# Writing a normalization's rows on ScalarE with a scale and a bias in place of VectorE, in a fused macaron kernel

## The chip, the cores and the metric

The kernel runs on one core of a Trainium2 chip, and one execution is the whole program: two macaron layers on an input of 8 batches of 512 tokens by 128 channels. The metric is the device time of one execution in microseconds (us), as the median of several runs. Engines are named as the profile names them: PE is TensorE (PEld its weight loads), DVE is VectorE, ACT is ScalarE, POOL is GpSimd, SP is SyncE.

## The reference, cut to what matters

```python
def _layernorm(x, axis=-1, eps=1e-05):
    m = jnp.mean(x, axis=axis, keepdims=True)
    v = jnp.var(x, axis=axis, keepdims=True)
    return (x - m) / jnp.sqrt(v + eps)
...
x = x + 0.5 * _L0_ffn_ref(_layernorm(x, axis=-1), ...)   # router + 8 experts, top 2, capacity 80
x = x + _L0_attn_ref(_layernorm(x, axis=-1), ...)        # latent attention, 16 heads, causal
x = x + 0.5 * _L0_ffn_ref(_layernorm(x, axis=-1), ...)   # the same experts again
x = x + 0.5 * _L1_ffn_ref(_layernorm(x, axis=-1), ...)   # channel mixing with the token before
x = x + _L1_attn_ref(_layernorm(x, axis=-1), ...)        # attention, 16 heads, block mask
x = x + 0.5 * _L1_ffn_ref(_layernorm(x, axis=-1), ...)
```

Every one of the six steps normalizes the rows of each of the eight batches, so there are 48 normalizations of 512 rows by 128 channels.

## The kernel before, in words

The residual stream of all eight batches stays in SBUF (`xs`, one tile of 128 partitions by 4 row tiles by 128 channels for each batch). Two attention layers of eight batches with 16 heads each make 256 heads. They form the backbone of the main loop: for each head `n` there are three ticks, `b` = 0, 1, 2, which hold the score blocks 512 wide, 256+128 wide and 384 wide.

In a tick each engine does its part of the backbone first:

- PE multiplies queries by keys for head `n + 8` (`by_query`, for the row maxima) and keys by queries for head `n` (`by_key`). Both use two PSUM banks in turn, so `by_query` of a tick waits until DVE has read the bank of two ticks before, and `by_key` until ACT has.
- DVE takes row maxima of the `by_query` block (`maxima`, L1124, tile `qmax`).
- ACT writes the exponentials of the `by_key` block (`weights`, L903, tile `prob`).
- POOL zeroes the masked corner of those exponentials (`hide`, L797).

Everything else is laid into the ticks by a plan that is computed before any engine's code is emitted: a list of steps for each tick, in one order for all engines, where `("next",)` moves to the next tick. Each engine walks the same plan and emits the steps it has a function for in its `side` table, after its backbone part of that tick. Each engine's instruction queue is in order, so a step that waits holds back what that engine has behind it. On ACT the copies `max_rows` (tile `mrow`) and `take_outputs` (tile `pvs`) follow the side steps of a tick with `b` = 2. A prologue (one plan entry without a head) does the first expert block, without any backbone beside it.

One normalization is three steps of that plan, two ticks apart: `("stats")`, `("apply")`, `("turn")`.

- `stats` on DVE (`norm_stats`): four `bn_stats` (L957), four `bn_aggr` (L960, tile `mv` with mean and variance side by side), one addition of epsilon (L962, tile `veps`), with waits of DVE on itself between them (`link`). On POOL the same step is `norm_rstd` (L759): `veps` to the power -0.5, tile `rstd`.
- `apply` on DVE (`norm_apply`, L972): four `tensor_scalar` of 128x128, subtract the mean and multiply by `rstd`, tile `xn`.
- `turn` on PE (L1170): four transposes of `xn`, which wait for the last of the four, and on ACT the copy of the result out of PSUM (L817 or L824, tile `xt`), from which the next products start.

There are three sets of these tiles (`d` = 0, 1 for the experts and the mixing of the two batches of a pair, `d` = 2 for the attention). What follows a turn: for `d` = 2 the steps `q`, `v`, `k` (PE products with `aq`, `av`, `ak`; ACT first parts L878 and values L884; DVE residues L1078); for `d` = 0, 1 either the router's products (`h1`, L832) or the mixing (`mix` on DVE, L1085 and L1087). The steps `xd` are ACT copies of the dispatched rows (L817, tile `xd`) for which the experts' first products (tiles `xd`, `ew_sb`) wait.

```python
def norm(d, l, i):
    return [("stats", d, l, i), NEXT, NEXT, ("apply", d, l, i), NEXT, NEXT, ("turn", d, l), NEXT]
```

Of the kernel before, what the change touches and what calls it, by code (L numbers as in the profile page):

```python
# [10 lines left out]
ALU = mybir.AluOpType  # L11
ACT = mybir.ActivationFunctionType
AX = mybir.AxisListType

P = 128
B, T, C = 8, 512, 128
NT = T // P
# [11 lines left out]
PAIR = 2  # L29
# [28 lines left out]
COL_EB1, COL_RB1, COL_RB2 = 0, E * NC, E * NC + NC  # L58
# [5 lines left out]
def macaron(nc, x, dq, uq, dkv, uk, uv, wo0, rw1, rb1, rw2, rb2, rw3, rb3, ew1, eb1, ew2, eb2,  # L64
            wq, bq, wk, bk, wv, bv, wo, bo, att_scale, w_r, w_k, w_v, mu_r, mu_k, out):
    ctx = ExitStack()
    with ctx:
        def sb(name, shape, dt=F32):
            return ctx.enter_context(nc.sbuf_tensor(name, shape, dt))

        def sem(name):
            s = ctx.enter_context(nc.semaphore(name))
            sems.append(s)
            return s

        def sem_ring(name, n):
            return [sem(f"{name}_{i}") for i in range(n)]
# [10 lines left out]
        bias = sb("bias", [P, BIASES])  # L88
# [23 lines left out]
        xs = [sb(f"x{i}", [P, NT, C]) for i in range(GROUP)]  # L112

        LNS = PAIR + 1
        rows = [sb(f"xn{d}", [P, NT, ROW if d < PAIR else C]) for d in range(LNS)]
        xn = [t[:, :, 0:C] for t in rows]
        xt = [sb(f"xt{d}", [P, 1 + T]) for d in range(LNS)]
        stats = [sb(f"stats{d}", [P, NT, 6]) for d in range(LNS)]
        mv = [sb(f"mv{d}", [P, NT, 2]) for d in range(LNS)]
        veps = [sb(f"veps{d}", [P, NT]) for d in range(LNS)]  # L120
        rstd = [sb(f"rstd{d}", [P, NT]) for d in range(LNS)]

        work = sb("work", [P, NT * SLOTS_B])
        dispt = [sb(f"dispt{s}", [P, SC, T]) for s in range(PAIR)]
        xd = sb("xd", [P, PAIR, SLOTS_B])
# [328 lines left out]
        EXPERTS_LN = ((0, 1, 2, 3, 4, 6, 7, 9), (0, 1, 2, 3, 5, 6, 8, 10))  # L454
# [175 lines left out]
        dve_chain = sem("dve_chain")  # L630
        ln_var = sem_ring("ln_var", LNS)
        ln_rstd = sem_ring("ln_rstd", LNS)
        ln_xn = sem_ring("ln_xn", LNS)
        ex_in = sem_ring("ex_in", PAIR)
        ex_out = sem_ring("ex_out", PAIR)
# [2 lines left out]
        sends = sem_ring("sends", PAIR)  # L638
# [9 lines left out]
        q_parts = sem("q_parts")  # L648
        k_parts = sem("k_parts")
# [21 lines left out]
        SENDS = 16 * TOPK * NT  # L671
# [29 lines left out]
        with nc.Block() as block:  # L701
# [53 lines left out]
            @block.gpsimd  # L755
            def _(pool):
                def norm_rstd(d, l, i):
                    pool.wait_ge(ln_var[d], l + 1)
                    pool.tensor_tensor(rstd[d][:, :], veps[d][:, :], half[:, :], ALU.pow).then_inc(ln_rstd[d], 1)  # L759

                def send(m, s, k, t):
                    if k == 0 and t == 0:
                        pool.wait_ge(rows_in[s], m + 1)
                        if m:
                            pool.wait_ge(fetched[s], 16 * m)
                    pool.indirect_dma_start(out=sent[s], out_offset=bass.IndirectOffsetOnAxis(ap=to_row[s][:, k, t:t + 1], axis=0),  # L766
                                            in_=rows[s][:, t, :], in_offset=None, bounds_check=SLOTS_B - 1,
                                            oob_is_err=False).then_inc(sends[s], 16)

                def split(a, step, parts, res, mid, done):  # L770
                    pool.wait_ge(*took(step, a))
                    pool.tensor_copy(parts[1][:, :], res).then_inc(mid, 1)
                    pool.wait_ge(mid, a + 1)
                    pool.tensor_tensor(parts[2][:, :], res, parts[1][:, :], ALU.subtract).then_inc(done, 1)

                def split_max(u):

                    pool.wait_ge(sq_use, FULL * (u + 1))
                    if u >= 2:
                        pool.wait_ge(mt_mm, u - 1)  # L780
                    top_m, r, part = qmax[:, u % 2, :, :], qmr[:, u % 2, :, :], qmp[:, u % 2, :, :, :]
                    pool.tensor_copy(part[:, :, 0, :], top_m).then_inc(max_hi, 1)
                    pool.wait_ge(max_hi, u + 1)
                    pool.tensor_tensor(r, top_m, part[:, :, 0, :], ALU.subtract).then_inc(max_res, 1)
                    pool.wait_ge(max_res, u + 1)
                    pool.tensor_copy(part[:, :, 1, :], r).then_inc(max_mid, 1)
                    pool.wait_ge(max_mid, u + 1)
                    pool.tensor_tensor(part[:, :, 2, :], r, part[:, :, 1, :], ALU.subtract).then_inc(max_parts, 1)

                def hide(k, b):  # L790

                    pool.wait_ge(ex, NB * k + b + 1)
                    v, blocks_of = prob[:, k % PRING, PROB_AT[b]:PROB_AT[b] + P], []
                    if b == 1:
                        v = prob[:, k % PRING, PROB_AT[b]:PROB_AT[b] + 2 * 256].rearrange("p (i q) -> p i q", i=2)[:, :, 0:P]
                        blocks_of = [[0, 2]]
                    pool.affine_select(out=v, in_=v, compare_op=ALU.is_ge, fill=0.0, base=0, pattern=blocks_of + [[1, P]],  # L797
                                       channel_multiplier=-1).then_inc(cut, 1)

                side = {"stats": norm_rstd, "send": send,  # L800
                        "q": lambda a: split(a, "q", qpart, qres, q_mid, q_parts),
                        "k": lambda a: split(a, "k", kpart, kres, k_mid, k_parts)}
                for n, b, steps in plan:
                    if n is not None:
                        if b == 0 and (u := starts(n, MAX_AT)) is not None:
                            split_max(u)
                        if 0 <= n < HEADS:
                            hide(n, b)
                    for step in steps:
                        if step[0] in side:  # L810
                            side[step[0]](*step[1:])

            @block.scalar
            def _(act):
                def copy_step(dst, src, *step):
                    act.wait_ge(*full(*step))
                    act.activation(dst, src, ACT.Copy).then_inc(taken[nth[step] % 2], 1)  # L817

                def norm_turned(d, l):
                    b = room("turn", d, l)  # L820
# [8 lines left out]
                def hidden(name, dst, col):  # L829
                    def step(m, s, c):  # L830
                        act.wait_ge(*full(name, m, s, c))
                        act.activation(dst(m, s)[:, c, :], bank(room(name, m, s, c)), ACT.Relu,  # L832
                                       bias=bias[:, col + c:col + c + 1]).then_inc(taken[nth[name, m, s, c] % 2], 1)
                    return step
# [82 lines left out]
                def max_rows(u):  # L917
                    act.wait_ge(mt_mm, u + 1)
                    if u:
                        act.wait_ge(max_in[(u - 1) % 2], 16 * ((u - 1) // 2 + 1))  # L920
                    act.activation(mrow[:, :], max_rows_ps, ACT.Copy).then_inc(mt_sb, 1)

                side = {"turn": norm_turned, "h1": hidden("h1", h1_of, COL_RB1), "h2": hidden("h2", h2_of, COL_RB2),
                        "lg": lambda m, s: copy_step(lg_of(m, s), bank(room("lg", m, s)), "lg", m, s), "exp": exponentials,
                        "xd": slots_turned, "f1": expert_in, "f2": expert_out, "eo": outputs_turned,
                        "q": first_part("q", qpart, COL_BQ, q_hi), "k": first_part("k", kpart, COL_BK, k_hi), "v": values,
# [15 lines left out]
            def _(dve):  # L942
# [6 lines left out]
                def link(ins):  # L949
                    note(ins)  # L950
                    dve.wait_ge(dve_chain, chain[0])

                def norm_stats(d, l, i):
                    if d < PAIR and l in [EXPERTS_LN[d][m] for m in FIRST_EXPERTS]:
                        dve.wait_ge(x_in[i], 16)
                    for t in range(NT):
                        ins = dve.bn_stats(stats[d][:, t, :], xs[i][:, t, :])  # L957
                    link(ins)
                    for t in range(NT):
                        ins = dve.bn_aggr(mv[d][:, t, :], stats[d][:, t, :])  # L960
                    link(ins)
                    dve.tensor_scalar(veps[d][:, :], mv[d][:, :, 1], EPS, None, ALU.add).then_inc(ln_var[d], 1)  # L962

                def norm_apply(d, l, i):
                    dve.wait_ge(ln_rstd[d], l + 1)
                    if d == PAIR and l:
                        dve.wait_ge(q_parts, l)
                        dve.wait_ge(k_parts, l)
                    if d < PAIR and l - 1 in EXPERTS_LN[d]:
                        dve.wait_ge(sends[d], SENDS * (EXPERTS_LN[d].index(l - 1) + 1))  # L970
                    for t in range(NT):
                        ins = dve.tensor_scalar(xn[d][:, t, :], xs[i][:, t, :], mv[d][:, t, 0:1], rstd[d][:, t:t + 1],  # L972
                                                ALU.subtract, ALU.mult)
                    ins.then_inc(ln_xn[d], 1)

                def stamp(m):

# [150 lines left out]
                def normalize(u):  # L1128
# [4 lines left out]
                    if h == 0 and a and layer_of(a - 1):  # L1133
# [2 lines left out]
                                      rden[:, u % 2, :, :].unsqueeze(3).broadcast_to([P, NT, UNIT, HD]),  # L1136
                                      ALU.mult).then_inc(y_sb, 1)

                side = {"stats": norm_stats, "apply": norm_apply, "lgt": choose, "find": find, "mark": mark, "pos": places, "weights": weights, "xd": slot_owners, "dt": matrix_chunk,
                        "f1": expert_in, "f2": expert_out,  # L1140
                        "comb": lambda m, s: add_step(PAIR * EXPERTS_PAIR[m] + s, "comb", m, s),
                        "q": residue("q", q_hi, qpart, qres, COL_BQ, q_parts),
# [266 lines left out]
```

## Time and profile before

| what | value |
|---|---|
| median of 3 runs | 1556.97 us (1553.31 to 1564.46) |
| profiled execution, its own time | 1561.93 us |
| its span, first to last instruction | 1560.2 us |
| busy share PE / DVE / ACT / POOL | 85% / 60% / 46% / 36% |

The span is measured inside the profiled execution; its own time has 1.7 us around the span. That execution lies 5.0 us above the median of the runs and within their spread. Busy shares are of the span. The chain of waits follows the work that ended last back to the start, at each step to what released it. In the tables of groups a row reads: line, engine, operation, what it writes and reads, shapes, how many | busy us in total, mean ns of one | us that the engine sat idle just before them, and what ended that.

### The profile page before, as it was taken

To read this page: it belongs to the slowest core of one execution; us is meant where nothing else is said; L and a number is where in the kernel's file an instruction comes from. 1 tells how busy PE (TensorE), PEld (TensorE's weight loads), DVE (VectorE), ACT (ScalarE), POOL (GpSimd) and SP (SyncE) were. 2 spreads that over 40 slices of the span, in tenths; PEclk is the share of its full clock that TensorE was granted. 3 is DMA by queue.
4 is the path that set the end of the run, shared out by engine and by line. 5 is a ranking of instruction groups with operands and counts; after the bars stand their busy time and mean duration, and the time that the engine had idled before them with its cause. 6 is when DMAs were issued, how large, how long until landed. Compare 5 with 4: busy or idle time off the path is not lost.

```text
span 1560.2 us, 25567 instructions
## 1 busy us (share of the span) xinstructions
PE 1326.6 (85%) x8280; PEld 752.5 (48%) x8280; DVE 931.0 (60%) x3688; ACT 711.2 (46%) x1491; POOL 559.7 (36%) x1287
## 2 busy tenths in 40 slices
PE   1878488999999999889999999799998798887885
PEld 1336334654466447544574457443664365433442
DVE  6113254765577547665667556844767477786772
ACT  1222124554455445454455444554546364554553
POOL 1121113442344245343444334333544333334331
PEclk9988788999999999999999999999999999998888
DMA  7000201112020202021121102020211102022000
GB/s 222 17 25 7 73 28 46 47 31 65 14 87 12 82 9 77 20 63 34 35 66 61 34 13 87 11 82 5 64 36 45 52 21 73 19 79 74 23 16 14
DMA packets 49194, 72.97 MB, mean 47 GB/s; under 512 B 7113, under 2 KB 40796, under 8 KB 44454
## 3 DMA queue, kind: packets, MB, share of 16 engines
q1 hardware_dynamic: 41398, 61.72, 13.2%
q10 hardware_dynamic: 3568, 6.22, 1.3%
q0 software_dynamic: 4096, 3.40, 0.8%
q8 instruction: 67, 1.10, 0.3%
q14 instruction: 65, 0.53, 0.1%
HBM read 51.76 MB, written 24.36 MB: 49 GB/s over the span
## 4 chain that ended last, share of the span: by engine, by line
PE 63%; DVE 20%; issue 5%; DMA 3%; ACT 3%; POOL 3%; SPq 1%; POOLq 0%; DVEq 0%; ACTq 0%
PE ps L1158 58%; DVE ps L1124 7%; DVE xn L972 2%; PE ps L1170 2%; DVE stats L957 2%; DMA krep<-k_out 2%; PE ps L1359 1%; DVE dispt L1087 1%; PE ps L1348 1%; DVE mv L960 1%; DVE qmax L1124 1%; POOL sent L766 1%; DMA k_out<-kparts 1%; DVE x L1098 1%; DVE dispt L1095 1%
## 5 line engine op out<-in xcount | busy, mean ns | idle before, releaser
L1124 DVE CUSTOM_DVE_ANT_0 ps<-ps,mask 128x512 f32<-128x512 f32 (+3 forms) x1024 | 487.8, 510 | 316.9 <-PE ps L1158 313.7
L903 ACT ACTIVATE prob<-ps 128x384 f32<-128x384 f32 (+1 forms) x768 | 396.0, 525 | 385.9 <-PE ps L1158 381.8
L797 POOL TENSOR_SCALAR_AFFINE_SELECT prob<-prob 128x128 f32<-128x128 f32 (+1 forms) x768 | 268.9, 355 | 619.9 <-ACT prob L903 615.6
L1158 PE MATMUL ps<-krep,qrep 96*128 96x512 bf16 (+3 forms) x1024 | 284.4, 320 | 101.4 <-DVE qmax L1124 75.5
L1158 PE MATMUL ps<-qrep,krep 99*128 99x512 bf16 (+3 forms) x1024 | 280.2, 316 | 3.8 <-ACT prob L903 3.1
L1158 PEld LDWEIGHTS ps<-krep,qrep 96*128 96x128 bf16 x1024 | 96.1, 100 | 347.6 <-DVE qmax L1124 207.4
L1158 PE MATMUL ps<-dispt,rw_sb 128*128 128x512 f32 x480 | 215.9, 594 | 1.6 <-ACT dispt L832 1.6
L1158 PE MATMUL ps<-prob,vaug 128*9 128x512 f32 (+3 forms) x2048 | 182.3, 453 | 0.6 <-POOL prob L797 0.6
L766 POOL DMA_INDIRECT sent<-xn,to_row x128 | 127.5, 996 | 92.5 <-DVE to_row L1025 51.1
L1124 DVE DVE_READ_ACCUMULATOR2_ANT qmax<- 128x1 f32 x1024 | 144.0, 141 | 0.0
L1158 PEld LDWEIGHTS ps<-dispt,rw_sb 128*128 128x128 f32 x480 | 89.3, 190 | 96.7 <-issue 91.1
L832 ACT ACTIVATE work<-ps,bias 128x512 f32<-128x512 f32 x60 | 41.2, 687 | 164.9 <-PE ps L1158 164.9
L759 POOL TENSOR_TENSOR rstd<-veps,half 128x4 f32<-128x4 f32 x48 | 49.0, 1020 | 172.4 <-DVE veps L962 172.4
L1158 PEld LDWEIGHTS ps<-qrep,krep 99*128 99x128 bf16 x1024 | 92.9, 102 | 32.5 <-ACT prob L903 14.2
L1158 PE MATMUL ps<-xd,ew_sb 128*128 128x160 f32 x512 | 95.3, 323 | 3.1 <-DVE xt L1078 2.0
L1158 PEld LDWEIGHTS ps<-xd,ew_sb 128*128 128x128 f32 x512 | 81.9, 204 | 11.5 <-DVE xt L1078 2.8
L1158 PE MATMUL ps<-hx,ew_sb 128*128 128x160 f32 x512 | 82.8, 305 | 1.9 <-ACT hx L852 0.8
L1158 PE MATMUL ps<-xt,rw_sb 128*128 128x512 f32 x128 | 78.7, 715 | 1.8 <-ACT xt L817 1.6
L1158 PEld LDWEIGHTS ps<-hx,ew_sb 128*128 128x128 f32 x512 | 74.3, 192 | 11.8 <-issue 6.8
L1158 PEld LDWEIGHTS ps<-hx,dispt 128*128 128x128 f32 x640 | 74.0, 193 | 4.6 <-ACT hx L867 1.9
L1158 PE MATMUL ps<-hx,dispt 128*128 128x128 f32 x640 | 74.6, 276 | 1.5 <-ACT hx L870 1.5
L1158 PEld LDWEIGHTS ps<-prob,vaug 128*9 128x9 f32 x2048 | 37.8, 90 | 60.8 <-issue 35.3
(163 smaller groups left out, 1499.2 us busy)
## 6 DMA issues: line engine op xcount, KB each, us to landing
qrep<-q_out SPq DMA_DIRECT2D x96, 192.0 KB
krep<-k_out SPq DMA_DIRECT2D x96, 192.0 KB
q_out<-qparts SPq DMA_DIRECT2D x16, 384.0 KB, 2.5
k_out<-kparts SPq DMA_DIRECT2D x16, 384.0 KB, 2.5
dispt<-sent SPq DMA_DIRECT2D x16, 342.5 KB, 3.2
ew_sb<-L_ffn_eW ACTq DMA_DIRECT2D x1, 2048.0 KB, 13.0
x<-L_attn_x SPq DMA_DIRECT2D x8, 256.0 KB, 4.9
sent<-xn,to_row POOLq DMA_INDIRECT x128
```

Of the source, the lines that this page charges most:

```text
L759: pool.tensor_tensor(rstd[d][:, :], veps[d][:, :], half[:, :], ALU.pow).then_inc(ln_rstd[d], 1)
L766: pool.indirect_dma_start(out=sent[s], out_offset=bass.IndirectOffsetOnAxis(ap=to_row[s][:, k, t:t + 1], axis=0), in_=rows[s][:, t, :], in ...
L797: pool.affine_select(out=v, in_=v, compare_op=ALU.is_ge, fill=0.0, base=0, pattern=blocks_of + [[1, P]], channel_multiplier=-1).then_inc(c ...
L832: act.activation(dst(m, s)[:, c, :], bank(room(name, m, s, c)), ACT.Relu, bias=bias[:, col + c:col + c + 1]).then_inc(taken[nth[name, m, s ...
L903: act.activation(prob[:, k % PRING, PROB_AT[b]:PROB_TO[b]], bank(B0 + score_bank(k, b), 0, width(b)), ACT.Exp).then_inc(ex, 1)
L957: ins = dve.bn_stats(stats[d][:, t, :], xs[i][:, t, :])
L960: ins = dve.bn_aggr(mv[d][:, t, :], stats[d][:, t, :])
L972: ins = dve.tensor_scalar(xn[d][:, t, :], xs[i][:, t, :], mv[d][:, t, 0:1], rstd[d][:, t:t + 1], ALU.subtract, ALU.mult)
L1087: dve.scalar_tensor_tensor(dst, xdiff[s], bias[:, col:col + 1], xt[s][:, 0:T], ALU.mult, ALU.add).then_inc(mix[s], 1)
L1124: ins = dve.tensor_tensor_reduce(out=v, in0=v, in1=mask[:, T - size:T], scale=1.0, scalar=LOWEST, op0=ALU.add, op1=ALU.max, accum_out=qmax ...
L1158: return pe.matmul(o, left, right, start=start, stop=stop, skip_group_check=True)
L1170: ins = pe.transpose(bank(b, to * P, (to + 1) * P), src[:, t, :], ident[:, :])
```

## The change

DVE no longer writes the rows. The step `apply` moves from DVE's table to ACT's: four ACT `Identity` activations of 128x128, each with a per-row scale (`rstd`) and a per-row bias (`shift`). DVE negates the mean in place in `stats`, between the aggregation and the addition of epsilon, with a wait on itself. POOL, behind the power, waits for its own power and multiplies the negated mean by `rstd` into the new tile `shift`, with a new semaphore for which `apply` waits. The other waits of `apply` move along unchanged, as does the place of the step in the plan.

```diff
+        shift = [sb(f"shift{d}", [P, NT]) for d in range(LNS)]
...
                     pool.tensor_tensor(rstd[d][:, :], veps[d][:, :], half[:, :], ALU.pow).then_inc(ln_rstd[d], 1)
+                    pool.wait_ge(ln_rstd[d], l + 1)
+                    pool.tensor_tensor(shift[d][:, :], mv[d][:, :, 0], rstd[d][:, :], ALU.mult).then_inc(ln_shift[d], 1)
...
+                def norm_apply(d, l, i):
+                    act.wait_ge(ln_shift[d], l + 1)
...
+                    for t in range(NT):
+                        ins = act.activation(xn[d][:, t, :], xs[i][:, t, :], ACT.Identity, scale=rstd[d][:, t:t + 1],
+                                             bias=shift[d][:, t:t + 1])
+                    ins.then_inc(ln_xn[d], 1)
...
                     link(ins)
+                    link(dve.tensor_scalar(mv[d][:, :, 0], mv[d][:, :, 0], -1.0, None, ALU.mult))
                     dve.tensor_scalar(veps[d][:, :], mv[d][:, :, 1], EPS, None, ALU.add).then_inc(ln_var[d], 1)
-
-                def norm_apply(d, l, i):
-                    dve.wait_ge(ln_rstd[d], l + 1)
...
-                    for t in range(NT):
-                        ins = dve.tensor_scalar(xn[d][:, t, :], xs[i][:, t, :], mv[d][:, t, 0:1], rstd[d][:, t:t + 1],
-                                                ALU.subtract, ALU.mult)
-                    ins.then_inc(ln_xn[d], 1)
```

## Rows read from the trace of the kernel before

**Rows 1.** The page: busy time by engine, chain that ended last by engine and line

```profile
PE 1326.6 (85%) x8280; PEld 752.5 (48%) x8280; DVE 931.0 (60%) x3688; ACT 711.2 (46%) x1491; POOL 559.7 (36%) x1287
...
PE 63%; DVE 20%; issue 5%; DMA 3%; ACT 3%; POOL 3%; SPq 1%; POOLq 0%; DVEq 0%; ACTq 0%
PE ps L1158 58%; DVE ps L1124 7%; DVE xn L972 2%; PE ps L1170 2%; DVE stats L957 2%; DMA krep<-k_out 2%; PE ps L1359 1%; DVE dispt L1087 1%; PE ps L1348 1%; DVE mv L960 1%; DVE qmax L1124 1%; POOL sent L766 1%; DMA k_out<-kparts 1%; DVE x L1098 1%; DVE dispt L1095 1%
```

**Rows 2.** Waits, whole span: waiter <- releaser: us in total, times, longest

```profile
PE ps L1158 <- DVE qmax L1124: 75.5, 73, 2.5
...
PEld ps L1170 <- DVE xn L972: 37.1, 21, 7.9
```

**Rows 3.** Groups by line and shape on DVE and POOL, whole span

```profile
L972 DVE TENSOR_SCALAR xn<-x,mv,rstd 128x128 f32<-128x128 f32 x192 | 57.0, 357 | 5.8 <-POOL rstd L759 5.7
...
L962 DVE TENSOR_SCALAR veps<-mv 128x4 f32<-128x4 f32 x48 | 8.1, 170 | 1.6
...
L759 POOL TENSOR_TENSOR rstd<-veps,half 128x4 f32<-128x4 f32 x48 | 49.0, 1020 | 172.4 <-DVE veps L962 172.4
...
L784 POOL TENSOR_TENSOR qmr<-qmax,qmp 128x16 f32<-128x16 f32 x64 | 14.5, 226 | 5.4
```

**Rows 4.** Groups by line and shape on ACT, whole span

```profile
L852 ACT ACTIVATE hx<-ps,bias 128x160 f32<-128x160 f32 x128 | 43.4, 392 | 13.5 <-PE ps L1158 12.8
L832 ACT ACTIVATE work<-ps,bias 128x512 f32<-128x512 f32 x60 | 41.2, 687 | 164.9 <-PE ps L1158 164.9
...
L817 ACT ACTIVATE xt<-ps 128x512 f32<-128x512 f32 x40 | 23.9, 598 | 66.8 <-PE ps L1170 66.7
...
L892 ACT ACTIVATE dispt<-dispt 128x512 f32<-128x512 f32 x16 | 10.1, 630 | 0.5
...
L817 ACT ACTIVATE xd<-ps 128x128 f32<-128x128 f32 x16 | 4.4, 276 | 0.0
...
L409 ACT ACT_TABLE_LOAD x1 | 1.3, 1283 | 17.2 <-PE ps L381 17.2
```

**Rows 5.** Timeline of one normalization, 333 to 339 us: start us, us, engine

```profile
335.05 0.17 DVE L962 TENSOR_SCALAR veps<-mv 128x4 f32<-128x4 f32 x1
...
336.38 1.28 DVE L972 TENSOR_SCALAR xn<-x,mv,rstd 128x128 f32<-128x128 f32 x4
...
335.30 1.04 POOL L759 TENSOR_TENSOR rstd<-veps,half 128x4 f32<-128x4 f32 x1 [1.08 <-DVE veps L962]
...
335.08 0.49 ACT L903 ACTIVATE prob<-ps 128x384 f32<-128x384 f32 x1 [0.70 <-PE ps L1158]
335.46 0.59 ACT L915 ACTIVATE pvs<-ps 128x512 f32<-128x512 f32 x1
336.62 0.98 ACT L903 ACTIVATE prob<-ps 128x512 f32<-128x512 f32 x2 [0.56 <-PE ps L1158]
...
337.71 0.66 PE L1170 MATMUL ps<-ident,xn 128*128 128x128 f32 x4 [0.78 <-DVE xn L972]
```

**Rows 6.** Timeline just behind it, 338 to 347 us, ACT and DVE

```profile
341.90 0.74 DVE L1078 SCALAR_TENSOR_TENSOR xn<-ps,zcol,qparts 128x512 f32<-128x512 f32 x1
...
340.22 0.69 ACT L878 ACTIVATE qparts<-ps,zcol 128x512 bf16<-128x512 f32 x1 [0.75 <-PE ps L1158]
```

**Rows 7.** Timeline, 384 to 388 us: POOL, PE and ACT

```profile
383.77 1.01 POOL L759 TENSOR_TENSOR rstd<-veps,half 128x4 f32<-128x4 f32 x1 [1.27 <-DVE veps L962]
...
387.04 0.53 PE L1158 MATMUL ps<-qrep,krep 99*128 99x256 bf16 x2
...
385.32 0.49 ACT L903 ACTIVATE prob<-ps 128x384 f32<-128x384 f32 x1 [1.51 <-PE ps L1158]
```

**Rows 8.** Timeline, 583 to 598 us: POOL, ACT and PE

```profile
585.77 1.04 POOL L759 TENSOR_TENSOR rstd<-veps,half 128x4 f32<-128x4 f32 x1 [2.13 <-DVE veps L962]
...
587.58 0.76 ACT L817 ACTIVATE xd<-ps 128x512 f32<-128x512 f32 x2
...
589.04 2.45 PE L1158 MATMUL ps<-xd,ew_sb 128*128 128x160 f32 x8
```

More of the change, by code:

```diff
@@ L632, in macaron @@
         ln_rstd = sem_ring("ln_rstd", LNS)
+        ln_shift = sem_ring("ln_shift", LNS)
         ln_xn = sem_ring("ln_xn", LNS)
@@ L817, in copy_step @@
                     act.activation(dst, src, ACT.Copy).then_inc(taken[nth[step] % 2], 1)
+                def norm_apply(d, l, i):
+                    act.wait_ge(ln_shift[d], l + 1)
+                    if d == PAIR and l:
+                        act.wait_ge(q_parts, l)
+                        act.wait_ge(k_parts, l)
+                    if d < PAIR and l - 1 in EXPERTS_LN[d]:
+                        act.wait_ge(sends[d], SENDS * (EXPERTS_LN[d].index(l - 1) + 1))
+                    for t in range(NT):
+                        ins = act.activation(xn[d][:, t, :], xs[i][:, t, :], ACT.Identity, scale=rstd[d][:, t:t + 1],
+                                             bias=shift[d][:, t:t + 1])
+                    ins.then_inc(ln_xn[d], 1)
                 def norm_turned(d, l):
@@ L921, in max_rows @@
                     act.activation(mrow[:, :], max_rows_ps, ACT.Copy).then_inc(mt_sb, 1)
-                side = {"turn": norm_turned, "h1": hidden("h1", h1_of, COL_RB1), "h2": hidden("h2", h2_of, COL_RB2),
+                side = {"apply": norm_apply, "turn": norm_turned, "h1": hidden("h1", h1_of, COL_RB1), "h2": hidden("h2", h2_of, COL_RB2),
                         "lg": lambda m, s: copy_step(lg_of(m, s), bank(room("lg", m, s)), "lg", m, s), "exp": exponentials,
@@ L961, in norm_stats @@
                     link(ins)
+                    link(dve.tensor_scalar(mv[d][:, :, 0], mv[d][:, :, 0], -1.0, None, ALU.mult))
                     dve.tensor_scalar(veps[d][:, :], mv[d][:, :, 1], EPS, None, ALU.add).then_inc(ln_var[d], 1)
-                def norm_apply(d, l, i):
-                    dve.wait_ge(ln_rstd[d], l + 1)
[L966 to L970, printed above, removed]
-                    for t in range(NT):
-                        ins = dve.tensor_scalar(xn[d][:, t, :], xs[i][:, t, :], mv[d][:, t, 0:1], rstd[d][:, t:t + 1],
-                                                ALU.subtract, ALU.mult)
-                    ins.then_inc(ln_xn[d], 1)
                 def stamp(m):
@@ L1137, in normalize @@
                                       ALU.mult).then_inc(y_sb, 1)
-                side = {"stats": norm_stats, "apply": norm_apply, "lgt": choose, "find": find, "mark": mark, "pos": places, "weights": weights, "xd": slot_owners, "dt": matrix_chunk,
+                side = {"stats": norm_stats, "lgt": choose, "find": find, "mark": mark, "pos": places, "weights": weights, "xd": slot_owners, "dt": matrix_chunk,
                         "f1": expert_in, "f2": expert_out,
```

## The prediction

> **What bounds the kernel now.** I read the page first: PE is busy 85% of the span and makes up 63% of the chain that ended last; DVE makes up 20%, ACT 3% [rows 1]. So DVE is worth relieving in principle and ACT looks free. The step in question, L972, shows as 2% of the chain, some 31 us of 1560. A chain says what ended last, though, not what would end last next, so I went on to the waits: 21 times PE's weight load for the turn waits for the rows `xn`, 37.1 us in all [rows 2]. In those 21 places out of 48 DVE is not in the way because it is busy; the normalization itself is the path: statistics, epsilon, power on POOL, rows, turn. Whoever writes the rows, the turn comes when they are done.
>
> The timeline of one such place shows it [rows 5]. Epsilon is added until 335.22, the power runs from 335.30 to 336.34, the rows are written from 336.38 to 337.66, and the turn starts at 337.71, 0.78 us after PE was free. The rows begin 40 ns behind the power: already before the change, POOL and not DVE's queue decides when they start. ACT at that time has ended the exponentials of the same tick at 335.57, copies `pvs`, and is at the next exponentials at 336.62.
>
> **The change part by part.** Durations come from the profiled execution of 1561.93 us, which lies 5.0 us above the median of 1556.97; I add the sum to the median, since a difference of some tens of us is not changed by 0.3%.
>
> *DVE.* It loses 192 instructions, 57.0 us busy, 1.19 us for each normalization [rows 3]. It gains 48 negations of 128x4. The addition of epsilon, of the same shape and strides, takes 170 ns with 33 ns of idle time ahead of it (1.6 us over 48), so one costs 0.20 us, 9.7 us in all. Bounds: 0 where PE is late anyway, 0.20 where the statistics are on the path. I take 0.20, as it stands ahead of the power.
>
> *POOL.* It gains 48 multiplications of 128x4, each behind a wait on its own power. Below, the nearest row is a subtraction of 128x16, 226 ns [rows 3]; above, the power itself, of the same kind and shape, 1020 ns. Nearest in arithmetic is the subtraction: 0.23, and 0.08 for POOL's wait on itself, an estimate of the size of POOL's delay behind `veps` (335.30 less 335.22) [rows 5]. So 0.31, 14.9 us of POOL in all; upper end 1.10.
>
> *ACT.* It gains 192 activations of 128x128 with a pointer for scale and one for bias, SBUF to SBUF. No row has this. A PSUM copy of 128x128 takes 276 ns. A bias pointer adds 89 (687 against 598 at 128x512). Reading SBUF adds some 32 (630 against 598). With two pointers that makes 276 + 178 + 32 = 486. Neighbours overlap: 128 activations of 392 ns sum to 50.2 us but are busy 43.4 us, in pairs, so 0.106 for each pair [rows 4]. Four in a row: 4 x 0.486 - 3 x 0.106 = 1.63 us, against 1.19 on DVE. Bounds: 4 x 0.276 - 0.32 = 0.79 with pointers and SBUF for nothing, and 4 x 0.687 = 2.75 at the price of a block four times as wide. I take 1.63; 78 us of ACT in all.
>
> *The path of a normalization that PE waits for.* From epsilon to turn it grows by 0.20 (negation) + 0.31 (shift) + 1.63 - 1.19 (rows) = 0.95 us. 21 such places: 20.0 us.
>
> *What queues behind the new wait on ACT.* This is where ACT's free time stops being free. ACT reaches `apply` when the exponentials of that tick are done, at 335.57 in rows 5, but `shift` is ready at 336.34 + 0.20 + 0.31 = 336.85. So ACT stands for 1.3 us and then writes rows until 338.5. Behind it in the same queue are the copy of `pvs`, the next exponentials (at 336.62 before) and whatever the next ticks put on ACT; the masking on POOL and PE's `by_key`, two ticks later, wait for those. Three patterns, counted in the plan:
> - Six times a normalization of set 1 follows one tick behind the turn's set 2, and its rows now stand on ACT ahead of the first part of `q` (340.22 before), whose DVE residue starts at 341.90 [rows 6]. Two `apply` steps and the copies between bring the residue to about 343.2: 1.3 us, of which 0.95 is counted above. 6 x 0.35 = 2.1 us.
> - Five times rows are written between router sends, away from the turn [rows 7]. Power until 384.78, shift 385.29, rows until 386.9, the exponentials of 385.32 from there until 387.4; `by_key`, at 387.04 before, starts 0.4 us late. 2.0 us.
> - Three times the `xd` copies stand behind [rows 8]. Power until 586.81, shift 587.32, rows until 588.95, then `pvs` and the exponentials, then `xd`, which ended at 588.34 and now ends near 590.7; the experts' first products move from 589.04 to 590.7. 3 x 1.6 = 4.8 us.
>
> Eight more, in the mixing pairs, have room between the power and DVE's turn to write; there the negation alone counts, 8 x 0.20 = 1.6 us. The remaining five (two in the prologue's shadow, three with slack) I put at 0.5 us in all.
>
> *What DVE's relief gives back.* After each `apply` DVE's maxima come 1.19 us earlier. That counts only where PE's next wait is for maxima: 75.5 us in 73 waits over the span [rows 2], most of them behind statistics, which stay and grow. I take a tenth, 7 us; bounds 0 and the 31 us of L972 on the chain.
>
> Sum: 20.0 + 2.1 + 2.0 + 4.8 + 1.6 + 0.5 - 7 = 24 us. 1557 + 24 = 1581 us, 1.5% slower.
>
> **The rivals.**
> *DVE's relief decides (faster).* If the chain's account is right, L972's 31 us go, 9.7 us of negations come, and what ACT does is hidden by its 54% of idle time [rows 1]: 1557 - 21 = 1536 us. For it: DVE is solid without a gap from 333.1 to 338.3 us around rows 5. It decides if the rows on ACT end before PE comes to the turn in most of the 21 places, which needs ACT at 0.79 us for four. Against it: the rows begin right behind the power. The Trainium skill (Perfetto Trace Analysis, Optimizing Scalar/DVE Operations) speaks for this rival: it says that work which ScalarE and VectorE can both do may be moved to ScalarE if VectorE is saturated. Over the span VectorE is at 60%, and this trace bears the rule out only in the stretches around normalizations.
>
> *Everything is absorbed (no change).* PE's later waits on other things take up the delays, as the places are some 30 us apart: 1557 to 1567 us. For it: in rows 7 PE, not a wait, was behind the turn. Against: PE is 63% of the chain, so what it loses it seldom finds again.
>
> *Dearer than taken (slower still).* If POOL's multiplication costs what the power does, the shift is 0.8 us later; in the 21 + 5 + 3 places that is 23 us more: 1604 us. For it: same kind, shape and engine as the 1020 ns row; against: a power is not a product.
>
> *The change does something else.* If ACT had to load a function table at each `apply` and again for the exponentials, 96 loads of 1283 ns would add 123 us. Against it: L878 runs between exponentials all along, and the profile holds one load [rows 4]. I give it no chance of its own.
>
> **How the numbers follow.** Forecast 0.6 (its own range 1568 to 1597), relief 0.12, absorbed 0.16, dearer 0.12. A measurement of this kernel can tell about 1% from no change, 1541 to 1573 us. Faster by more: most of the relief, 0.10. Within: absorbed, and a little from the edges of the others, 0.20. Slower: 0.70. The range reaches from the foot of the absorbed case, 1556, to just over the dearer case's 1604: 1606; outside lie the relief and the dearer case's tail.
>
> **What would show each step.** In the changed kernel's profile: L972 gone from DVE, four ACT activations of near 0.49 us busy 1.6 us for each normalization; the POOL product near 0.23 us; the negation near 0.17; turns that wait for rows written by ACT, over 37.1 us and more often than 21 times; ACT waiting for `shift` around 30 times, of the order of 1 us each. ACT's share near 50%, DVE's near 56%. The forecast is wrong if ACT's rows end before PE reaches the turn, or if PE's waits on maxima shrink by more than those on rows grow.

## The result, and the profile after

The changed kernel takes 1602.74 us (median of 4 runs, 1598.71 to 1607.49) against 1556.43 for the kernel before (4 runs beside them): a ratio of 1.0285 [1.0256, 1.0314], 44 us slower by the ratio (46 between the medians). The forecast was 1581 us: the side and the range hold, the size does not, since the loss is 44 us and not 24. The profiled execution took 1599.78 us with a span of 1598.0, which is 37.8 us more than the span before; sums over a trace are made against that number.

The page of the changed kernel, busy time, the granted clock in 40 slices, and the chain by engine and line (to be held against [rows 1]):

```profile
PE 1345.6 (84%) x8280; PEld 761.4 (48%) x8280; DVE 889.3 (56%) x3544; ACT 781.3 (49%) x1683; POOL 568.3 (36%) x1335
...
PEclk9988788998999999999999989898999798888888
...
PE 65%; DVE 16%; ACT 6%; issue 3%; POOL 3%; DMA 3%; SPq 1%; POOLq 0%; ACTq 0%; DVEq 0%
PE ps L1163 60%; DVE ps L1129 5%; ACT xn L831 3%; PE ps L1175 2%; DVE stats L973 2%; DMA krep<-k_out 2%; PE ps L1364 1%; POOL rstd L761 1%; ACT prob L919 1%; DVE dispt L1092 1%; PE ps L1353 1%; DVE mv L976 1%; DVE qmax L1129 1%; DVE x L1103 1%; DMA k_out<-kparts 1%
```

DVE lost 41.7 us of work and its share of the chain fell from 20% to 16%; still the program is longer. The rows were 2% of the chain as `DVE xn L972` and are 3% as `ACT xn L831`: the same step, longer, on another engine. And one figure has no counterpart in the forecast: PE, whose 8280 instructions are the same, is busy 1345.6 us instead of 1326.6. The granted clock, as the list of cores gives it over the span, is 0.906 after and 0.924 before.

The waits of the changed kernel, whole span (waiter <- releaser: us, times, longest), for [rows 2]:

```profile
ACT xn L831 <- POOL shift L763: 83.9, 36, 19.9
PE ps L1163 <- DVE qmax L1129: 79.6, 71, 2.5
...
PEld ps L1175 <- ACT xn L831: 52.0, 22, 9.0
...
DVE xn L1083 <- ACT qparts L894: 37.3, 14, 7.8
```

Turns wait for rows 22 times and 52.0 us, where it was 21 times and 37.1. PE's waits on maxima did not shrink (75.5 before). ACT stands in front of `shift` 36 times; somewhat over half of the 83.9 us are five waits of 3.0 to 19.9 us, four of them in the first 200 us and one in the last 20, and most of the others are of the order of 1 us. The last row is a consequence further on: the residues of DVE wait for the first parts that ACT now delivers late (15.9 us in 9 waits before).

The new operations, groups of the changed kernel by line and shape:

```profile
L831 ACT ACTIVATE xn<-x,shift,rstd 128x128 f32<-128x128 f32 x192 | 78.9, 482 | 84.0 <-POOL shift L763 83.9
...
L763 POOL TENSOR_TENSOR shift<-mv,rstd 128x4 f32<-128x4 f32 x48 | 9.5, 199 | 3.8
...
L978 DVE TENSOR_SCALAR mv<-mv 128x4 f32<-128x4 f32 x48 | 8.2, 170 | 1.6
```

Every piece cost what the forecast gave it: 482 ns for a row activation (486 forecast) and 78.9/48 = 1.64 us for four; 170 ns and 0.03 us of idle time for the negation (0.20); 199 ns and 3.8/48 = 0.08 us for POOL's product with its wait (0.31). From epsilon to turn that makes 0.20 + 0.28 + 1.64 - 1.19 = 0.93 us, where the forecast had 0.95.

The same normalization as in [rows 5] and [rows 6], timeline of the changed kernel, 334 to 349 us (start us, us, engine):

```profile
335.48 0.17 DVE L978 TENSOR_SCALAR mv<-mv 128x4 f32<-128x4 f32 x1
...
335.68 0.17 DVE L979 TENSOR_SCALAR veps<-mv 128x4 f32<-128x4 f32 x1
...
335.93 1.04 POOL L761 TENSOR_TENSOR rstd<-veps,half 128x4 f32<-128x4 f32 x1 [1.29 <-DVE veps L979]
...
336.55 0.39 PE L1163 MATMUL ps<-krep,qrep 96*128 96x512 bf16 x1 [1.14 <-DVE qmax L1129]
...
337.05 0.20 POOL L763 TENSOR_TENSOR shift<-mv,rstd 128x4 f32<-128x4 f32 x1
...
337.29 1.65 ACT L831 ACTIVATE xn<-x,shift,rstd 128x128 f32<-128x128 f32 x4 [1.29 <-POOL shift L763]
...
338.84 0.58 ACT L931 ACTIVATE pvs<-ps 128x512 f32<-128x512 f32 x1
...
338.99 0.77 PE L1175 MATMUL ps<-ident,xn 128*128 128x128 f32 x4 [1.42 <-ACT xn L831]
...
340.81 2.08 PE L1163 MATMUL ps<-xt,aq 128*128 128x512 f32 x2 [0.36 <-ACT xt L821]
...
341.55 1.65 ACT L831 ACTIVATE xn<-x,shift,rstd 128x128 f32<-128x128 f32 x4 [0.42 <-POOL shift L763]
...
342.68 1.92 PE L1163 MATMUL ps<-av,xt 128*128 128x128 f32 x8
...
343.11 0.67 ACT L894 ACTIVATE qparts<-ps,zcol 128x512 bf16<-128x512 f32 x1
...
343.80 0.75 DVE L1083 SCALAR_TENSOR_TENSOR xn<-ps,zcol,qparts 128x512 f32<-128x512 f32 x1 [3.06 <-ACT qparts L894]
```

Down to the turn this is the forecast: ACT stands 1.29 us, the copy of `pvs` slips from 335.46 to 338.84 (0.4 us of it because the whole place comes that much later in this trace), PE waits 1.42 us instead of 0.78. Then comes what the forecast left out. The two products with `aq` take 2.08 us and the eight with `av` 1.92. In the kernel before, same place:

```profile
339.06 1.13 PE L1158 MATMUL ps<-xt,aq 128*128 128x512 f32 x2 [0.17 <-ACT xt L817]
...
340.02 1.05 PE L1158 MATMUL ps<-av,xt 128*128 128x128 f32 x8
```

The windows say why (columns: stretch, its us, busy us and count of PE, PEld, DVE, ACT and POOL, granted clock, DMA share, GB/s). Kernel before, the stretch of [rows 5] and [rows 6], then a late one with several waiting turns:

```profile
333.00:346.00 13.00, 10.24 (x63) 4.70 (x62) 12.79 (x52) 7.66 (x15) 7.16 (x16) 1.00 0.15 40
...
1350.00:1410.00 60.00, 49.74 (x361) 24.02 (x360) 49.47 (x190) 35.32 (x75) 27.25 (x71) 0.94 0.21 63
```

The changed kernel, about the same work:

```profile
333.00:349.00 16.00, 12.97 (x64) 6.63 (x63) 10.86 (x46) 10.35 (x22) 8.12 (x20) 0.79 0.16 48
...
1376.00:1442.00 66.00, 53.21 (x362) 26.50 (x360) 47.05 (x181) 39.75 (x87) 28.00 (x74) 0.87 0.18 57
```

With 63 and 64 matmuls PE is busy 10.24 us at a granted clock of 1.00 (2.4 GHz) and 12.97 us at 0.79, a mixture of the two levels of 1.2 and 2.4 GHz; what came before the fall is PE standing 1.14 us for maxima at 336.55 and 1.42 us for rows at 338.99. In the late stretch 361 and 362 matmuls take 60 and 66 us, of which 3.5 are PE being busy longer. The Trainium skill (Perfetto Trace Analysis, Matmul Optimizations) says that the matmul engine scales its power with utilization and that matmuls should run back to back; this trace agrees, 1.00 against 0.79.

### The profile page after: what moved, and what is told of

Same layout as the page of the kernel before. It is cut to its first block, busy times and chain, and to the rows that moved or that the text cites. A ratio compares the mean times of both kernels' runs of the same rounds, so it can differ in the third digit from the quotient of the medians.

```text
span 1598.0 us, 25663 instructions
## 1 busy us (share of the span) xinstructions
PE 1345.6 (84%) x8280; PEld 761.4 (48%) x8280; DVE 889.3 (56%) x3544; ACT 781.3 (49%) x1683; POOL 568.3 (36%) x1335
## 4 chain that ended last, share of the span: by engine, by line
PE 65%; DVE 16%; ACT 6%; issue 3%; POOL 3%; DMA 3%; SPq 1%; POOLq 0%; ACTq 0%; DVEq 0%
PE ps L1163 60%; DVE ps L1129 5%; ACT xn L831 3%; PE ps L1175 2%; DVE stats L973 2%; DMA krep<-k_out 2%; PE ps L1364 1%; POOL rstd L761 1%; ACT prob L919 1%; DVE dispt L1092 1%; PE ps L1353 1%; DVE mv L976 1%; DVE qmax L1129 1%; DVE x L1103 1%; DMA k_out<-kparts 1%
## 5 line engine op out<-in xcount | busy, mean ns | idle before, releaser
L1163 PE MATMUL ps<-krep,qrep 96*128 96x512 bf16 (+3 forms) x1024 | 290.3, 326 | 103.8 <-DVE qmax L1129 79.6
L1163 PE MATMUL ps<-qrep,krep 99*128 99x512 bf16 (+3 forms) x1024 | 285.9, 322 | 5.6 <-ACT prob L919 5.0
L831 ACT ACTIVATE xn<-x,shift,rstd 128x128 f32<-128x128 f32 x192 | 78.9, 482 | 84.0 <-POOL shift L763 83.9
L1175 PE MATMUL ps<-ident,xn 128*128 128x128 f32 x192 | 43.0, 366 | 45.4 <-ACT xn L831 45.4
```

Of the source, the lines that this page charges most:

```text
L831: ins = act.activation(xn[d][:, t, :], xs[i][:, t, :], ACT.Identity, scale=rstd[d][:, t:t + 1], bias=shift[d][:, t:t + 1])
L1163: return pe.matmul(o, left, right, start=start, stop=stop, skip_group_check=True)
L1175: ins = pe.transpose(bank(b, to * P, (to + 1) * P), src[:, t, :], ident[:, :])
```

## The experiments

Two theories stand against each other in most of the expectations. The first is the prediction's: statistics, negation, power, shift and rows are one path to the turn, and each link costs its length where PE waits. The second: the path matters little, and the loss comes from ACT's queue, where work stands behind the wait for `shift`. Ratios are to the kernel before, with 95% intervals.

**shift_wait_dve: the negation and POOL's product alone.** The kernel before with both added; DVE still writes the rows, waiting for `shift` instead of `rstd`.

```diff
+                    pool.wait_ge(ln_rstd[d], l + 1)
+                    pool.tensor_tensor(shift[d][:, :], mv[d][:, :, 0], rstd[d][:, :], ALU.mult).then_inc(ln_shift[d], 1)
...
+                    link(dve.tensor_scalar(mv[d][:, :, 0], mv[d][:, :, 0], -1.0, None, ALU.mult))
...
-                    dve.wait_ge(ln_rstd[d], l + 1)
+                    dve.wait_ge(ln_shift[d], l + 1)
...
-                                                ALU.subtract, ALU.mult)
+                                                ALU.add, ALU.mult)
```

> The kernel before with the change's negation on DVE and its product on POOL, but DVE still writes the rows (negated mean added, times rstd) and waits for the product. Theory 1 (the longer path from epsilon to turn, and the granted clock that falls as PE waits longer): 0.20 + 0.28 us in each of the 21 places where PE waits for rows, 10 us, and some 5 us by a lower clock, so about 1571 us (1.005 to 1.015 of before). Theory 2 (what queues behind the wait on ACT is the cost): ACT waits for nothing new here, so about 1558 us (0.998 to 1.004).

Measured: 1574.67 us, 1.0108 [1.0062, 1.0153], or 17 us. The path theory holds: with ACT's work untouched, 0.48 us more ahead of the rows costs 1.1%. PE is busy 1328.8 us, only 2.2 more than before; its idle time, the span less that, grew by 12.1 us, from 233.6 to 245.7.

**act_bare: the rows on ACT alone.** The changed kernel without negation and product; the rows wait for `rstd` and take a column of zeros as bias, so the mean is not subtracted.

```diff
-                    act.wait_ge(ln_shift[d], l + 1)
+                    act.wait_ge(ln_rstd[d], l + 1)
...
-                                             bias=shift[d][:, t:t + 1])
+                                             bias=zcol[:, 0:1])
...
-                    link(dve.tensor_scalar(mv[d][:, :, 0], mv[d][:, :, 0], -1.0, None, ALU.mult))
```

> The changed kernel without the negation and without POOL's product: ACT writes the rows with rstd as scale and a column of zeros as bias, so the subtraction of the mean is left out. Both pointers and all four activations stay. Theory 1: 0.48 us less in the 21 places, 10 us, and some of the clock back, so about 1585 us (1.013 to 1.022 of before). Theory 2: ACT still stands 0.8 us and writes 1.64 us ahead of what is queued there; a third of the stand goes, so about 1595 us (1.022 to 1.028).

Measured: 1587.25 us, 1.0164 [1.0114, 1.0214], or 26 us. The two halves make 17 + 26 = 43 of the 44 us, so they add up within their uncertainties of 7 and 8 us. PE is busy 1343.8 us in this kernel: nearly the whole 19 us by which PE's instructions stretched belongs to the rows on ACT. Yet PE's idle time grew by only 7.6 us here (1585.0 less 1343.8 is 241.2), less than in shift_wait_dve. So the sum of PE's waits does not say how far the clock falls; which waits do was not separated.

**neg_behind: the negation off the path.** It stands behind the addition of epsilon, beside POOL's power; the product waits for it.

```diff
-                    link(dve.tensor_scalar(mv[d][:, :, 0], mv[d][:, :, 0], -1.0, None, ALU.mult))
                     dve.tensor_scalar(veps[d][:, :], mv[d][:, :, 1], EPS, None, ALU.add).then_inc(ln_var[d], 1)
+                    dve.tensor_scalar(mv[d][:, :, 0], mv[d][:, :, 0], -1.0, None, ALU.mult).then_inc(ln_var[d], 1)
```

> The changed kernel with the negation moved behind the addition of epsilon on DVE, so that it runs beside POOL's power, which takes 1.01 us and hides its 0.2 us; POOL's product waits for it. The result stays that of the reference. Theory 1: 0.20 us less in the 21 places and behind the 11 others, 4 to 6 us, and a little clock: about 1596 us (1.022 to 1.027 of before). If the path is not what counts: 1603 us (1.0285).

Measured: 1593.96 us, 1.0239 [1.0203, 1.0275]. That is 0.46% or 7 us below the changed kernel, though the intervals overlap; 0.20 us in the forecast's 21 turns and 8 mixings would be 5.8.

**split: half of the rows on each engine.** neg_behind with row tiles 0 and 1 written by DVE and 2 and 3 by ACT, and a turn that waits for both.

```diff
-                    for t in range(NT):
+                    for t in range(2, NT):
                         ins = act.activation(xn[d][:, t, :], xs[i][:, t, :], ACT.Identity, scale=rstd[d][:, t:t + 1],
...
+                    for t in range(2):
+                        ins = dve.tensor_scalar(xn[d][:, t, :], xs[i][:, t, :], mv[d][:, t, 0:1], rstd[d][:, t:t + 1],
+                                                ALU.add, ALU.mult)
+                    ins.then_inc(ln_xv[d], 1)
...
                     pe.wait_ge(ln_xn[d], l + 1)
+                    pe.wait_ge(ln_xv[d], l + 1)
```

> The kernel of the run with the negation behind epsilon, but DVE writes the first two row tiles (negated mean added, times rstd, as soon as the power is there) and ACT only the last two, with scale and bias. ACT stands as long, then writes 0.86 instead of 1.64 us; the rows end 0.28 + 0.86 us behind the power, about where they ended before the change. Theory 1: the path is that of before, so within 0.6% of before, about 1562 us. Theory 2: ACT's queue is still held by the stand of 1.1 us and 0.86 us, two thirds of it, so about 1580 us (1.012 to 1.018).

Measured: 1564.75 us, 1.005 [1.0033, 1.0067]. ACT waits for `shift` as often as in the changed kernel, but the turns wait less. Waits of this kernel:

```profile
ACT xn L833 <- POOL shift L765: 80.2, 36, 19.7
...
PEld ps L1190 <- ACT xn L833: 34.6, 19, 8.0
```

So ACT standing is not by itself the loss: 36 stands and 80.2 us of them remain, and 1.9 of the 2.4% that neg_behind had are gone with two rows less on ACT. The second theory, in the strength of its expectation, falls.

**apply_last: the rows behind everything else on ACT.** In the changed kernel ACT does `apply` at the end of its tick, after the other steps and copies.

```diff
-                        if step[0] in side:
+                        if step[0] in side and (n is None or step[0] != "apply"):
                             side[step[0]](*step[1:])
...
+                    for step in steps:
+                        if n is not None and step[0] == "apply":
+                            norm_apply(*step[1:])
```

> The changed kernel with one difference in ACT's order: in a tick of the main loop the rows come after everything else of that tick (the other steps, the copies mrow and pvs), not at their place in the plan. Wait for shift, rows and path to the turn stay. Theory 1 (path and clock): no change, 1603 us (1.026 to 1.031 of before). Theory 2 (what queues behind the wait on ACT): in the six pairs the copies of q and v come 1.6 us earlier and pvs 0.5 us everywhere, 6 to 12 us back, so about 1594 us (1.020 to 1.025).

Measured: 1597.32 us, 1.0258 [1.0237, 1.028]. The intervals overlap with the changed kernel's, so what the order within a tick costs lies near 0.3% and isn't told from nothing. What the rows hold back across ticks is not tested by it.

**after_gap3 and before_gap3: a third tick between statistics and rows.** The same edit in the changed kernel and in the one before; the turn moves a tick later with the rows.

```diff
-            return [("stats", d, l, i), NEXT, NEXT, ("apply", d, l, i), NEXT, NEXT, ("turn", d, l), NEXT]
+            return [("stats", d, l, i), NEXT, NEXT, NEXT, ("apply", d, l, i), NEXT, NEXT, ("turn", d, l), NEXT]
```

> The changed kernel with rows three ticks behind the statistics in the plan instead of two (the turn also moves one tick). ACT reaches the rows one tick later, when shift is ready, so it stands for little, and PE reaches the turn a tick later. If the stand and the late turn are the cost (both theories), most of the 46 us come back: 1565 to 1575 us (1.005 to 1.012). If the work added on ACT, 79 us, is what counts, little comes back: 1598 us.

> The kernel before with the same third tick between statistics and rows. PE's 37 us of waiting for rows in 21 turns shrink, but what follows each turn moves a tick later in a plan of the same length: 1550 to 1560 us (0.995 to 1.002).

Measured: 1592.96 us, 1.0223 [1.0201, 1.0244], and 1574.03 us, 1.010 [1.0076, 1.0124]. Neither came where the theories put it. The tick itself costs the kernel before 1.0%, and its turns wait longer than without it (45.9 us in 19 waits, against 37.1 in 21). The changed kernel came nearest to the third case of its expectation, in which ACT's added work counts and little comes back. Against its own control, though, the change costs 1.2% with the third tick (1.0223 against 1.010) and 2.85% without: more than half of the loss goes where there is a tick more to wait in. Waits of after_gap3:

```profile
ACT xn L831 <- POOL shift L763: 45.8, 6, 19.5
...
PEld ps L1175 <- ACT xn L831: 44.9, 20, 8.9
```

Six stands of ACT are left of 36, and PE's turns wait no longer than in the control. So the 1.2% that remains isn't the wait for `shift`. In the two profiled executions most of it is PE being busy longer with the same instructions, 1342.3 us at a clock of 0.909 against 1329.7 at 0.917; PE's idle time is 249.4 us against 244.9. What lowers the clock there, with the negation and ACT's 79 us of rows still in the kernel, was not tested.

**rows_twice: is DVE's relief worth anything?** In the changed kernel DVE also writes the rows, into a tile that nobody reads.

```diff
+                def again(d, l, i):
+                    dve.wait_ge(ln_rstd[d], l + 1)
+                    for t in range(NT):
+                        link(dve.tensor_scalar(unread[:, :], xs[i][:, t, :], mv[d][:, t, 0:1], rstd[d][:, t:t + 1],
+                                               ALU.add, ALU.mult))
```

> The changed kernel in which DVE, at the step where it wrote the rows before, writes them as well, into a tile that nothing reads, with a wait on itself behind each of the four (about 1.5 us for each normalization instead of the 1.19 that the change took away). ACT's rows are the ones that count. If DVE's relief gives back what the prediction put down for it, 7 us, the time goes up by that or more, with the waits 9 us: about 1611 us (1.031 to 1.038 of before). If the relief is worth nothing, 1600 to 1604 us (1.0285 as the changed kernel, within 0.3%).

Measured: 1610.03 us, 1.0338 [1.0308, 1.0368], 0.53% (with an uncertainty of 0.42) or 8 us above the changed kernel. Group of this kernel:

```profile
L985 DVE TENSOR_SCALAR unread<-x,mv,rstd 128x128 f32<-128x128 f32 x192 | 67.8, 353 | 11.0 <-POOL rstd L762 5.7
```

With the links, that is (67.8 + 11.0 - 5.7)/48 = 1.5 us for each normalization; for the 1.19 us that the change took off DVE the relief comes to some 6.5 us, with an uncertainty of 5. The forecast had 7.

**keep_busy: the clock, first form.** Four bf16 products of 128x512 into the bank of the turn, ahead of the wait for the rows, which the transposes then overwrite.

```diff
+                    if d == PAIR and l >= 2 or d < PAIR and l >= 12:
+                        b = claim("turn", d, l)
+                        for _ in range(4):
+                            mm(bank(b), ident_b[:, :], mask[:, :])
                     pe.wait_ge(ln_xn[d], l + 1)
```

> The changed kernel with four extra bf16 products of 128x512 on PE ahead of the wait for rows, into the PSUM bank that the turn then overwrites, in the 19 turns of the main loop where PE waits (set 2 from its third, the mixing of the second layer). Theory 1 with the granted clock as a cost of its own: PE's busy time rose by 19 us with the same work, as the mean clock fell from 0.924 to 0.906; with PE kept busy through the waits the clock stays at its higher level and 8 to 15 us come back, though some turns start later by the extra products: about 1592 us (0.99 to 0.997 of the changed kernel; mean clock above 0.915). If the clock is only a mark of the waits and costs nothing by itself: 1603 us or more, as the extra products can only delay.

Measured: 1597.88 us, 1.0256 [1.022, 1.0292] at a mean clock of 0.925. Inconclusive: the clock rose, but the edit reached 22 turns and not the 19 of its expectation, some of which hardly wait, and there the products can delay a turn that was ready.

**busy_waits: the same at the 18 turns that wait.** The edit is shown against keep_busy.

```diff
-                    if d == PAIR and l >= 2 or d < PAIR and l >= 12:
+                    if d == PAIR and l in (2, 3, 4, 6, 7, 8, 10, 12, 14, 15) or d < PAIR and l >= 12:
```

> The changed kernel with the four extra products of the earlier run, but only at the 18 turns of the main loop where PE waits for rows, not at the four others of set 2 where it does not. The earlier run brought the clock back and gave 8 us back in the last stretch, but lost some 6 us elsewhere. If the clock is a cost of its own: 8 to 16 us back, 1588 to 1595 us (1.018 to 1.025 of before). If it is not: 1598 us or more (1.026 and over).

Measured: 1589.78 us, 1.0195 [1.0155, 1.0235] at a mean clock of 0.922: 0.9%, or 14 us with an uncertainty of 8, below the changed kernel, by added work alone. The window, the two sets of products that had slowed down, and the group of the added products (54 of 72 recorded) in this kernel:

```profile
333.00:349.00 16.00, 12.47 (x67) 5.94 (x67) 11.81 (x50) 11.62 (x25) 9.74 (x21) 1.00 0.08 29
```

```profile
338.80 1.12 PE L1163 MATMUL ps<-xt,aq 128*128 128x512 f32 x2 [0.52 <-ACT xt L821]
339.76 1.05 PE L1163 MATMUL ps<-av,xt 128*128 128x128 f32 x8
```

```profile
L1163 PE MATMUL ps<-mask,ident_b 128*128 128x512 bf16 x54 | 18.5, 461 | 1.8 <-issue 1.1
```

The stretch that had 0.79 has 1.00 again, and the products that took 2.08 and 1.92 us take 1.12 and 1.05, as before the change. PE's page total of 1339.5 us less 18.5 of added products leaves 1321.0 for its own work, less than before the change.

**busy_waits_before and split_busy: the fill in the other kernels.** Two products instead of four at the same turns, in the kernel before and in split; these added products are called the fill below.

> The kernel before with two such products at the same 18 turns. Its waits there are 0.3 to 0.8 us each and its clock mostly stays high, so there is little to win: between 0.4% faster and 0.4% slower, 1551 to 1563 us. It is the control for the run above and may be faster than both kernels.

> The kernel with two row tiles on DVE and two on ACT, with two such products at the same 18 turns. If the 0.5% that the split lost is path and clock together, a part comes back: 1555 to 1565 us (0.998 to 1.005 of before); if the loss is ACT's stand alone: 1565 us or more.

Measured: 1551.68 us, 0.9939 [0.9915, 0.9963] at a mean clock of 0.938, and 1558.75 us, 1.0003 [0.9983, 1.0023] at 0.935. The fill helps by 0.5 to 0.9% in all three kernels, and the kernel before with it is faster than split and the changed kernel with theirs. The kernel before had such losses already: with a fill on both sides, two products there and four in the changed kernel, the change costs 1.0195/0.9939, or 2.6%. That is 4 us less than without, with an uncertainty of 9.

## Why the prediction was right in direction and short in size

*The place.* Right. Whoever writes the rows, the turn comes when they are done: negation and product alone cost 17 us (shift_wait_dve; in the forecast, 0.51 us in 21 turns and 1.6 us for mixing made 12), and leaving only half of the rows on ACT takes 1.9% off (split). In four late turns that PE waited for, held place by place against the kernel before, the turn came 0.93 to 0.95 us later after its statistics.

*The pieces.* Right: 482, 199 and 170 ns, ACT's stand of 1.29 us, shares of 49% and 56%. At the `xd` copies of [rows 8] the experts' products were to be 1.6 us late; PE stands 1.56 us there (timeline of the changed kernel, 583 to 600 us):

```profile
595.49 2.47 PE L1163 MATMUL ps<-xd,ew_sb 128*128 128x160 f32 x8 [1.56 <-ACT xd L821]
```

*DVE's relief.* Right in size, 6.5 us by rows_twice, though with an uncertainty of 5. The rival in which it decides is out, as the change made the kernel slower. The Trainium skill (Perfetto Trace Analysis, Optimizing Scalar/DVE Operations) says that moving work to ScalarE may make sense if VectorE is saturated; VectorE was so only in stretches (12.79 of 13.00 us at 333 to 346 us, 60% over the span), and where it was, this trace shows the turn later all the same. "Absorbed" is out as well. So is the dearer product, at 199 ns, although its 1604 us is close to what came. That the result lies inside the stated range is therefore partly luck: the forecast's own range ended at 1597 us, and the part above it was there for a dearer product that did not come.

*The sum.* This step failed. Places matched in the two traces, with what each class added to the span of the profiled execution:

| places | forecast, us | in the trace, us |
|---|---|---|
| turns followed by a set 1 normalization one tick behind (6) | 7.8 | 12.7 |
| turns from 1350 us on (10) | 9.5 | 11.4 |
| `xd` copies (3) | 4.8 | 6.0 |
| router sends (5) | 2.0 | 4.8 |
| mixing (8) | 1.6 | 4.5 |
| turns ahead of a DMA wait (2) | 1.9 | -2.7 |
| the rest | 3.4 | 1.1 |
| sum | 31.0 | 37.8 |

The forecast took 7 off its 31 for the relief; in the trace the relief is inside the rows. What it has no term for is the granted clock. Where waits of PE became longer it fell, at 339 us for one, and where busy_waits filled such a wait it stayed up; work that nobody had touched became longer, 19.0 us over the span, of which act_bare has 17.2 and shift_wait_dve 2.2. By the pages, these 19.0 us and 18.8 us of PE standing longer (252.4 against 233.6) are the whole 37.8; the forecast's 24 us were waits and nothing else. Not all of the 19.0 need be loss, as slower work of PE also shortens a wait behind it. How much of it is time can be estimated from the fills: in the kernel before, two products took PE's own work from 1326.6 to 1305.6 us (1313.2 less 7.6 of products) and the time down by 9.5, or 0.45 us for each us; in the changed kernel 24.6 us gave 14, or 0.57. An estimate from both is 19.0 x 0.45 to 0.57, about 10 us. keep_busy, which can also delay turns that were ready, gave less, some 4 us (uncertainty 7) for 29.7 us of PE's own work (from 1345.6 to 1315.9, which is 1343.5 less 27.6 of products). The direct differences are wide, 14 us (uncertainty 8) from filling the changed kernel alone and 4 (uncertainty 9) from filling both. That the lower clock costs time in the changed kernel is shown; how much of the change's own loss it is, is an estimate.

So 24 + 10 = 34 us of the 44, against 38 between the two spans. What stays open is some 4 to 10 us, with an interval of the ratio that is itself 9 us wide. It sits in the first, fourth and fifth row of the table, each some 3 to 5 us above its forecast with the clock's part in it. The residue that waits for ACT, 3.06 us at 343.80 and 37.3 us over the span, belongs to the first of them; how much of it is ACT's queue and how much PE's slower products wasn't separated, and apply_last, which reorders ACT only within a tick, gave some 4 us.

## What to carry to other kernels

Work moved off a busy engine pays as far as the next thing the program waits for is that engine; here that was worth some 6.5 us, while PE waited for the step itself, which became 0.93 us longer by way of the idler engine. When a change lengthens waits of PE, add a term for the granted clock, from rows of the same product at either level, on top of the waits. And where PE waits for a microsecond again and again, a few unneeded products in the wait may be worth more than the rearrangement one has in mind.

## What was not expected of the hardware

Added work made three kernels faster. Thirty-six bf16 products of 128x512 whose result is overwritten took 0.6% off the kernel before (0.9939 [0.9915, 0.9963]) and raised the mean granted clock from 0.924 to 0.938. And a wait can cost more after it is over: after 1.14 and 1.42 us of standing, the same two products took 2.08 us instead of 1.13, and the next eight 1.92 instead of 1.05; with the wait filled they took 1.12 and 1.05. The sum of the waits does not tell it: 12.1 us more of PE standing left its busy time nearly as it was (2.2 us more, shift_wait_dve), and 7.6 us more came with 17.2 (act_bare).
